# A graph kernel: another order of the first tile's steps, identity products in front, and scatters that begin two tiles later

### Which function is being tuned?

```python
def _rgcn_layer(h, basis, comp, loop_w, bias, src, dst, etypes, enorm):
    hsrc = h[src]
    coef = comp[etypes]
    msg = jnp.zeros_like(hsrc)
    for b in range(basis.shape[0]):
        msg = msg + coef[:, b:b + 1] * (hsrc @ basis[b])
    msg = msg * enorm
    agg = jax.ops.segment_sum(msg, dst, num_segments=h.shape[0])
    return agg + bias + h @ loop_w
...
h = jnp.maximum(_layernorm(x, axis=-1), 0.0)
# inside the network, h_init = h:
enorm = _time_decay(etimes, current_time)   # exp(-0.1 * td / max(td))
h = jax.nn.relu(_rgcn_layer(h, basis1, comp1, loop_w1, bias1, src, dst, etypes, enorm))
h = jax.nn.relu(_rgcn_layer(h, basis2, comp2, loop_w2, bias2, src, dst, etypes, enorm))
h = h + h_init
...
return x + (h - mu) * jax.lax.rsqrt(var + LN_EPS) * ln_g + ln_b
```

### What was edited?

Scatters of layer 1 begin at tile 22. TensorE runs ten products of the identity with itself after VectorE's age steps. ScalarE issues only the loads of the first two basis blocks at the start and those of the other three after it has split the first two; it makes the first tile's hi part before the second tile's standard deviation. VectorE splits the first basis block before it measures the first tile, and makes the first tile's lo part before it measures the second.

```diff
     MR = 20
-    LAG = 20
+    LAG = 22
...
+    WARM = 10
...
             pe.wait_ge(s_const, 3)
+            pe.wait_ge(s_td, 3)
+            for i in range(WARM):
+                pe.matmul(psS[:, 0:P], ident[:], ident[:], start=True, stop=True)
...
         def _(act):
-            for b in range(NBK):
+            def load_basis1(b):
                 for kh in range(KH):
                     act.dma_start(basis_raw[:, kh, b * W2:(b + 1) * W2],
...
+            for b in range(2):
+                load_basis1(b)
             act.preload_act_table(ACT.Sqrt)
             act.wait_ge(s_const, 3)
...
                         act.wait_ge(s_basis_raw[b], 32)
                         split_basis(0, b)
+                    for b in range(2, NBK):
+                        load_basis1(b)
                     std_e(0)
                     norm_e(0)
                     split_loop(0)
+                    hi_e(0)
                     std_e(1)
                     act.wait_ge(s_basis_raw[2], 32)
                     split_basis(0, 2)
                     norm_e(1)
-                    hi_e(0)
...
                     age_edges()
+                    split_basis(0, 0)
                     measure_e(0, 0, 0)
                     aggregate_e(0)
-                    split_basis(0, 0)
                     rstd_e(0)
                     nmr_e(0)
+                    split_basis(0, 1)
+                    lo_e(0, 0)
                     measure_e(1, 1, 0)
                     aggregate_e(1)
                     split_loop(0)
-                    split_basis(0, 1)
                     rstd_e(1)
                     nmr_e(1)
+                    split_basis(0, 2)
                     scale_ages()
-                    split_basis(0, 2)
-                    lo_e(0, 0)
                     split_basis(0, 3)
                     split_basis(0, 4)
```

### What does the profiler show before the change?

The page is one execution under the profiler, slowest core; times in us unless marked ns, Lnnn a source line. Parts: engine busy times, 40 slices in busy tenths (PEclk is TensorE's granted clock), DMA queues, the critical chain, the costliest instruction groups (busy, mean ns, idle before and its releaser), DMA issues.

```text
span 2328.9 us, 50012 instructions
## 1 busy us (share of the span) xinstructions
PE 2259.1 (97%) x13524; PEld 1996.9 (86%) x13524; DVE 1933.0 (83%) x5816; ACT 1141.4 (49%) x2664; POOL 1280.5 (55%) x999
## 2 busy tenths in 40 slices
PE   6998999999999979999999999999999999999996
PEld 5787888888888858888888888879999999999996
DVE  6776788877887777777777777778999999999997
ACT  4333333333333322222222222227888888888886
POOL 3223655544444334444444444436888888888887
PEclk9999999999999989999999999999999999999998
DMA  9997777766543334444444445446778877877784
GB/s 346 387 397 218 225 230 220 224 201 214 174 118 87 76 77 90 89 90 90 90 89 90 90 90 144 90 102 215 279 276 283 280 276 278 285 278 276 278 286 142
DMA packets 187552, 452.42 MB, mean 194 GB/s; under 512 B 23851, under 2 KB 95307, under 8 KB 187463
## 3 DMA queue, kind: packets, MB, share of 16 engines
q1 hardware_dynamic: 134470, 396.21, 48.6%
q0 software_dynamic: 50272, 52.68, 15.0%
q10 hardware_dynamic: 2720, 2.62, 0.3%
HBM read 259.02 MB, written 192.42 MB: 194 GB/s over the span
## 4 chain that ended last, share of the span: by engine, by line
PE 32%; DVE 23%; issue 8%; POOL 1%; DVEq 0%; DMA 0%; ACT 0%; POOLq 0%; ACTq 0%
PE psM L625 29%; DVE cst L1153 6%; DVE dst_row L1131 5%; DVE psM L1122 5%; DVE dst_row L1138 2%; DVE psS L1164 2%; PE psT L575 1%; DVE loA L888 1%; DVE loB L888 1%; DVE cnr L1144 1%; PE psS L588 0%; PE psS L586 0%; PE psM L669 0%; DVE cnr L1147 0%; PE psM L694 0%
## 5 line engine op out<-in xcount | busy, mean ns | idle before, releaser
L991 DVE SCALAR_TENSOR_TENSOR xg<-psM,cw,xg 128x256 f32<-128x256 f32 x1568 | 684.6, 478 | 316.1 <-PE psM L625 313.9
L625 PE MATMUL psM<-basis_hi,hiA 128*128 128x512 f32 x1960 | 790.4, 403 | 13.1 <-DVE loA L888 13.1
L625 PE MATMUL psM<-basis_lo,hiA 128*128 128x512 f32 x1960 | 769.8, 393 | 0.0
L625 PE MATMUL psM<-basis_hi,loA 128*128 128x512 f32 x1960 | 769.0, 392 | 0.0
L494 POOL DMA_INDIRECT agg<-magg,sidx x136 | 217.7, 1601 | 530.9 <-ACT magg L772 469.0
L625 PEld LDWEIGHTS psM<-basis_hi,loA 128*128 128x128 f32 x1960 | 369.6, 189 | 83.7
L625 PEld LDWEIGHTS psM<-basis_hi,hiA 128*128 128x128 f32 x1960 | 369.7, 189 | 77.3 <-issue 10.3
L625 PEld LDWEIGHTS psM<-basis_lo,hiA 128*128 128x128 f32 x1960 | 372.0, 190 | 61.3
L741 ACT ACTIVATE xg<-psM,cw 128x256 f32<-128x256 f32 x392 | 164.5, 471 | 351.7 <-DVE xg L1103 236.4
L552 POOL TENSOR_TENSOR xg<-dst_row,xg 128x512 f32<-128x512 f32 x196 | 254.0, 1296 | 125.8 <-DVE dst_row L1138 125.7
L545 POOL TENSOR_TENSOR xg<-xg,b_bc 128x512 f32<-128x512 f32 x196 | 253.4, 1293 | 7.2 <-issue 7.2
(11 more groups left out here) (100 smaller groups left out, 4369.1 us busy)
## 6 DMA issues: line engine op xcount, KB each, us to landing
xg<-in_x_dram SPq DMA_DIRECT2D x196, 512.0 KB, 5.4
agg<-agg_init SPq DMA_DIRECT2D x194, 512.0 KB
basis_raw<-agg SPq DMA_DIRECT2D x98, 512.0 KB, 6.6
dst_row<-agg SPq DMA_DIRECT2D x98, 512.0 KB, 4.1
out_dram<-xg SPq DMA_DIRECT2D x97, 512.0 KB, 4.8
pre_e<-xg SPq DMA_DIRECT2D x98, 128.0 KB, 3.9
xg<-pre_e SPq DMA_DIRECT2D x98, 128.0 KB, 3.4
dst_row<-in_dst_dram SPq DMA_DIRECT2D x10, 625.0 KB, 12.1
```

The costliest lines, as they stand in the source:

```text
L625: last = pe.matmul(psM[b][:], h[:, k % 2, kh * P:(kh + 1) * P], w[:, kh, b * W2:(b + 1) * W2], start=(n == 0), stop=(n == 3 * KH - 1))
L991: dve.scalar_tensor_tensor(out=acc[:, s, j], in0=psM[b][:, j * D:(j + 1) * D], scalar=cw[:, s, n + 2:n + 3], in1=acc[:, s, j], op0=ALU.mul ...
```

### How long did it take before?

| | before |
|---|---|
| median of 3 runs | 2329.33 us (2324.9 to 2331.05) |
| the profiled execution | 2330.96 us, span 2328.9 us |
| TensorE busy | 2259.1 us (97%) |
| TensorE weight loads busy | 1996.9 us (86%) |
| VectorE busy | 1933.0 us (83%) |
| ScalarE busy | 1141.4 us (49%) |
| GpSimd busy | 1280.5 us (55%) |
| granted TensorE clock, mean | 0.988 |

### What was expected?

TensorE was taken to bound layer 1 almost everywhere the change acts, except one hole. From 2329.3 us, 10 for the hole and 2 for the start were subtracted, giving 2317 us, range 2310 to 2324.

### Did it help?

The kernel needs nearly the same time, 0.26% less.

| | before | after |
|---|---|---|
| median | 2329.82 us (22 runs, 2324.43 to 2332.82) | 2322.97 us (22 runs, 2321.6 to 2326.84) |
| ratio | | 0.9974, 95% interval 0.9968 to 0.9979 |
| span of the profiled execution | 2328.9 us | 2320.1 us |
| granted TensorE clock, mean | 0.988 | 0.988 |

By the ratio the kernel is 6.1 us faster (0.0026 of 2329.8 us; the interval is 4.9 to 7.5 us; the two medians are 6.9 us apart), where 12 us were forecast. The two profiled executions are 8.8 us apart. One trace is a single draw, so the traces serve here to find places, and the ratios to tell sizes.

A forecast was written before the change was run, and what follows sets the result against it.

The forecast's parts named there:

- the hole: TensorE in layer 1, 204 to 220 us: 51 products short behind GpSimd's blocked gather; the whole 10 us expected back.
- The tail of the hole: TensorE, the 8 us after 204 to 212 us: 29 products, 12 short, at clock 0.74; counted in the 10 us.
- The step that failed: Start of layer 1: first products about 4 us earlier than 20.27 us, counted as 2 us of gain.
- the decay factors: Start of layer 1: they come at the end of ScalarE's splits, so the first combinations come little earlier; no separate size.
- The later wait for an x tile: After the start: a wait for a loaded x tile, tied to transfers, may take some gain back; no separate size.
- The identity products: TensorE at the start: they may spare part of a slow start; no separate size.
- The strongest way to slower: Last three basis loads land late, tile 0 starts 9 us later, hole moves to tile 25: about 2338 us; slower 0.02.

### Why was the prediction right in one part and wrong in the other?

**The main cause of the gain** is that GpSimd's in-order queue no longer holds a gather that TensorE needs soon. The first scatter must wait until the 98 clears of the sum table have landed; it started between 195.8 and 201.7 us in all seven traces, whatever the scatters' first tile was. With a beginning at tile 20 the gather of tile 23 stood behind it, and TensorE stood 8 us from 204 us on and then ran slowly, which is the hole spoken of below; with a beginning at tile 22 alone, the kernel took 2320.43 us, 0.9965 of before, and TensorE ran 41 or 42 products in every 8 us there. A beginning at tile 18 holds tile 21's gather: TensorE's wait was 16.1 us, 9 us of it before any scatter had run, and the kernel took 2338.49 us, 1.0041 of before. The prediction had this step, with 10 us, and the trace with the scatters at tile 22 alone shows 9.97; its measured ratio gives 8.2 us, with an interval of 5.4 to 10.9 that holds it.

**The tail of the hole** was counted in those 10 us, by products that were missing from 212 to 220 us, at a granted clock of 0.74. After the change the same window shows 1.00 and 41 products.

**The step that failed is the start.** The prediction counted 2 us of gain: "The new order should start the products about 4 us earlier", less what the first combinations and a later wait take. The products did start 5.4 us earlier (14.87 us against 20.27). But the change also held the last three basis loads back behind two splits, and this the prediction used only for the way in which the time might end slower. The last block landed at 25.6 us, and since the exponential for the edge weights stands behind its split on ScalarE, the first coefficients came 4.8 us later than before (28.38 us against 23.55; the traces of all kernels with the old start have 23.55 to 25.39 us). The new start alone, with the scatters at tile 20, took 2333.3 us, 1.0016 of before: a loss of 3.7 us (1.6 to 5.8). With the loads back in front and the rest of the change kept, ScalarE's wait of 6.62 us for the last block was gone, tile 3 ended 6.05 us earlier than in the full change, and the kernel took 2320.86 us against 2322.97: within 0.5 us of the time with the old start and the same scatters, 2320.43 us. So the late loads are what the start lost by. That the measured time still lies in the range of 2310 to 2324 us does not speak for this step, whose sign was wrong; the gain at the hole was the larger term.

**That the decay factors set the first combinations** was in the prediction ("the first combinations come little earlier"). In the kernel before it was not so: ScalarE's exponential for the factors began at 22.20 us, and the first coefficients, at 23.55 us, waited last for the coefficient rows that GpSimd gathers. With all loads in front they came at 23.61 us, waiting for those rows again; so the outcome that was named, hardly an earlier combination, came for another reason. In the full change the factors did come last, because their exponential stands behind the load that the change had moved, and this the prediction did not follow.

**The later wait for an x tile** (VectorE waiting for rows of x that SyncE loads) was expected to take back part of a gain. It is there, near 70 us, and works both ways: in the full change, 4.28 us late at tile 3, tile 5 was 1.81 us late, and with all loads in front, 1.77 us early at tile 3, it was 0.44 us early. So even a good start gained nothing that could be measured here: the new order with early loads took 2320.86 us, and the old start with the same scatters 2320.43 us.

**The identity products** were to spare part of a slow start. In the full change's trace the first tile's products take 0.39 to 0.40 us from 15.18 us on, where in the kernel before they took 0.63 us until 24.3 us. With the same start and the scatters at tile 20, TensorE stood 2.46 us behind the identity products, in place of 0.97, and its products took 0.63 us until 21.94 us: there the slow start was not spared. And in the full change TensorE then waited 4.68 us for the late block, and behind that wait it ran at 0.63 us again, at a granted clock of 0.50 from 28 to 36 us. They were not run by themselves, so their own worth stays open; no gain by them reached the end of the kernel, since the new order with them and early loads ends no earlier than the old one.

**The sum.** The prediction was 10 + 2 = 12 us of gain. The single parts, the scatters at tile 22 alone and the new start alone, measure 8.2 us of gain and 3.7 of loss, 4.5 us together; the whole measures 6.1 us (4.9 to 7.5), which the intervals of the parts allow.

**The strongest way to slower** was, in the prediction, that the last basis loads land so late that tile 0 starts 9 us later, and that the hole only moves on to tile 25. Half of it was right: the loads did land late. But tile 0's last addition came 3.3 us later and not 9, and there was no hole at tile 25, whose gather at 202.99 us nobody waited for.

### What carries over to other kernels?

When a queue runs in order, ask of each entry that may block what stands behind it and when that is wanted; moving the blocker two entries back cost nothing here and filled a hole of 10 us, though the blocker itself became free no earlier. Before a load is held back, look for what the DMA queues will do in its place: here they moved 45 GB/s for 3 us, against 250 before, and then the load met 6.25 MB of others. And follow the first result that a later stage needs back through every engine's queue, not only to the first product.

### What did the runs show that I had not expected?

- A load of 0.25 MB that was issued by 10.65 us landed at 25.6 us, some 15 us later, beside the target rows; the trace before gives 5.4 us as the median from issue to landing of the ten basis loads.
- The time from a gather's start to the use of its rows was not the same from run to run: 8.4 us in the kernel before (201.85 to 210.26 us, VectorE waiting for it), and 3.0 us with the scatters at tile 18 (197.72 to 200.69 us, VectorE waiting too). No run isolates what set it.
- A wait of 4.68 us of TensorE was followed by products at half the granted clock (0.50 from 28 to 36 us; 0.63 us for a product that takes 0.39 to 0.40 at the full clock). With the same start and the scatters at tile 20, a stand of 2.46 us behind the identity products was followed by the same 0.63 us.
- Executions of the same start code lay up to 1.88 us apart at the first tile, so the loss of the new start could be sized by timed runs only: one pair of traces gave 0.7 us by tile 20, the runs 3.7 us.
